# Distances stored step by step, and the slot embeddings taken earlier, in a gated stack with time warping

### Which function is being tuned?

```python
# layer 1: time warping of the context (small) onto the tokens (large)
D = sqrt(max(aa + bb - 2 * small @ large.T, 0))          # 1500 x 56 for each sequence
R[i, j] = D[i, j] + min(R[i-1, j], R[i, j-1], R[i-1, j-1])
path = backtrack(R)                                       # argmin of the three, from the corner
x = x + tanh(g_xattn[0]) * zeros.at[path_j].add(small[path_i])
# layer 2: soft mixture of 8 experts with 64 slots each
se = rms_norm(slot_embeds, gamma_slot)
logits = einsum('bsd,etd->bset', rms_norm(layernorm(x), gamma_x), se)
x = x + tanh(g_ffn[0]) * soft_moe(...)
# layer 3: linear of [x, mean of the context]; layer 4: top-2 mixture of 8 experts
```

### Which lines change?

`prod` is laid out with the step outside and the lane inside, where it had the lane outside and the step inside: the stores, the padding and the transposes' reads follow. The slot embeddings are loaded after unit 2 instead of 5, squared at unit 5 instead of 8, their scales made at unit 7 instead of 10, and they are scaled at unit 9 instead of 11. The warm-up matmuls at the start are 10 instead of 16. GpSimd's first squares no longer wait for the token sums `bb_up`.

```diff
-    START_WARM = 16
+    START_WARM = 10
-        prod = region_d[:, :].rearrange("p (l s) -> p l s", s=STEPS)
+        prod = region_d[:, :].rearrange("p (s l) -> p s l", l=P)
         def diagonal(q, c0, c1):
-            base = prod[0:N, lane(2 * q, c0), c0:c0 + 1]
+            base = prod[0:N, c0, lane(2 * q, c0):lane(2 * q, c0) + 1]
             return bass.AP(tensor=base.tensor, offset=base.offset,
-                           ap=[list(base.ap[0]), [LPB * STEPS, 2], [STEPS + 1, c1 - c0], [1, S]])
+                           ap=[list(base.ap[0]), [LPB, 2], [P + 1, c1 - c0], [P, S]])
-                if u == 5:
+                if u == 2:
                     sp.dma_start(se_n[:, :, :], slot_embeds...)
-            g.memset(prod[:, :, 0:C - 1], PAD_D2).then_inc(pads, 1)
-            g.memset(prod[:, :, S:STEPS], PAD_D2).then_inc(pads, 1)
-            g.memset(prod[:, 0:P:LPB, C - 1:S], PAD_D2).then_inc(pads, 1)
+            g.memset(prod[:, 0:C - 1, :], PAD_D2).then_inc(pads, 1)
+            g.memset(prod[:, S:STEPS, :], PAD_D2).then_inc(pads, 1)
+            g.memset(prod[:, C - 1:S, 0:P:LPB], PAD_D2).then_inc(pads, 1)
                 pool.wait_ge(ctx_part[u], 64)
-                if u == 0:
-                    pool.wait_ge(bb_up, TT)
-                if u == 8:
+                if u == 5:
                     act.wait_ge(se_in, 16)
                     ...
-                if u == 11:
+                if u == 9:
                     act.wait_ge(se_inv, 1)
                     ...
                     for s in range(s0, s1):
-                        last = T.transpose(bank(n % 3)[...], prod[0:N, :, s], ident[0:N, 0:N])
+                        last = T.transpose(bank(n % 3)[...], prod[0:N, s, :], ident[0:N, 0:N])
                 if u < UN:
                     add_squares(u)
-                if u == 10:
+                if u == 7:
                     slot_scales()
```

More of the change, by code:

```diff
@@ L745, in _ @@
                     for s in range(s0, s1):
-                        last = T.transpose(bank(n % 3)[:, (s - s0) * N:(s - s0 + 1) * N], prod[0:N, :, s],
+                        last = T.transpose(bank(n % 3)[:, (s - s0) * N:(s - s0 + 1) * N], prod[0:N, s, :],
                                            ident[0:N, 0:N])
```

### What does the profiler show before the change?

How to read it: one execution, slowest core, us unless ns; L and a number is a source line. 1 busy time by engine, 2 the same in 40 slices (tenths; PEclk the granted TensorE clock), 3 DMA queues, 4 the chain that set the end, 5 groups by cost and what they waited for, 6 DMA issues and landing times.

```text
span 305.9 us, 4350 instructions
## 1 busy us (share of the span) xinstructions
PE 232.1 (76%) x1372; PEld 148.6 (49%) x1372; DVE 195.4 (64%) x944; ACT 146.5 (48%) x299; POOL 35.2 (11%) x35
## 2 busy tenths in 40 slices
PE   7899977786666700000289989999998999999996
PEld 7565654443422300000179946323334867777885
DVE  7598889999999788888878769311222534231133
ACT  5677867576564600000408458655443167244330
POOL 7799900000010000000000000000000000000000
PEclk9999999999999965555599999999999599999999
DMA  5999525000000070000000000000000000000001
GB/s 155 229 209 243 128 65 209 3 0 0 1 1 0 1 274 0 1 0 1 0 2 3 2 0 0 0 2 0 0 2 1 0 0 3 0 0 2 0 0 32
DMA packets 17980, 12.02 MB, mean 39 GB/s; under 512 B 1693, under 2 KB 15782, under 8 KB 17958
## 3 DMA queue, kind: packets, MB, share of 16 engines
q1 hardware_dynamic: 17958, 11.75, 14.4%
HBM read 11.52 MB, written 0.23 MB: 38 GB/s over the span
## 4 chain that ended last, share of the span: by engine, by line
PE 47%; DVE 37%; SPq 5%; issue 4%; ACT 3%; DMA 2%; DVEq 0%
DVE region_w L1113 10%; PE ps L938 9%; PE ps L925 8%; DVE xsq_s L1134 6%; DVE xsq_s L1128 5%; PE ps L834 5%; PE ps L845 5%; SPq L365 5%; PE ps L770 4%; DVE xsq_s L1127 3%; DVE region_w L1105 3%; DVE region_x L1108 3%; DVE region_x L1097 2%; PE ps L866 2%; DMA ctx_n<-in_ctx_dram 2%
## 5 line engine op out<-in xcount | busy, mean ns | idle before, releaser
L759 PE MATMUL ps<-keys_x,ones 128*100 128x344 f32 x4 | 2.6, 802 | 44.1 <-ACT keys_x L559 44.1
L628 ACT ACTIVATE region_x<-ps,b_t 128x448 f32<-128x448 f32 x32 | 20.0, 634 | 23.6 <-PE ps L925 21.2
L938 PEld LDWEIGHTS ps<-region_w,region_x 128*128 128x128 f32 x256 | 29.6, 192 | 2.3 <-issue 2.0
L938 PE MATMUL ps<-region_w,region_x 128*128 128x128 f32 x256 | 29.7, 275 | 0.0
L443 POOL TENSOR_TENSOR region_x<-ctx_n 100x1280 f32<-100x1280 f32 x12 | 27.9, 2322 | 4.4 <-DVE bb_n L1043 2.9
L605 ACT ACTIVATE region_d<-ps,d_inv 128x512 f32<-128x512 f32 x32 | 20.2, 684 | 16.5 <-PE ps L834 16.5
L925 PE MATMUL ps<-xt_s,region_x 128*128 128x448 f32 x64 | 25.7, 545 | 0.4 <-ACT xt_s L469 0.4
L1113 DVE TENSOR_TENSOR_SCAN region_w<-region_x,region_w 128x100 f32<-128x100 f32 x50 | 21.3, 427 | 3.4 <-ACT region_w L529 1.0
L759 PEld LDWEIGHTS ps<-keys_x,ones 128*100 128x100 f32 x4 | 1.0, 276 | 44.8 <-issue 44.8
L1134 DVE CUSTOM_DVE_ANT_0 xsq_s<-xsq_s,region_x 128x101 f32<-128x101 f32 x70 | 18.6, 266 | 5.8 <-ACT region_x L546 1.9
L1128 DVE SCALAR_TENSOR_TENSOR xsq_s<-key,keys 128x100 f32<-128x100 f32 x70 | 21.9, 313 | 0.0
(11 more groups left out here) (186 smaller groups left out, 460.3 us busy)
## 6 DMA issues: line engine op xcount, KB each, us to landing
ctx_n<-in_ctx_dram SPq DMA_DIRECT2D x24, 240.0 KB
region_x<-in_L_ffn_W_dram SPq DMA_DIRECT2D x1, 2048.0 KB, 9.1
w_s<-in_L_ffn_w_dram SPq DMA_DIRECT2D x2, 256.0 KB, 4.2
ctx_n<-in_ctx_dram SPq DMA_DIRECT2D x24, 10.0 KB
se_n<-n_L_ffn_slot_embeds_dram SPq DMA_DIRECT2D x1, 256.0 KB, 5.9
x_s<-in_x_dram SPq DMA_DIRECT2D x2, 112.0 KB
out_dram<-x_s SPq DMA_DIRECT2D x4, 56.0 KB
wc_n<-in_L_xattn_W_dram SPq DMA_DIRECT2D x1, 128.0 KB
```

The costliest lines, as they stand in the source:

```text
L628: a.activation(tokens(ht_s[:, e % 2, q, :]), bank(n % 3)[:, 0:B * S].rearrange("p (b s) -> p b s", b=B), ACT.Gelu, bias=b1_t[:, n:n + 1]). ...
L938: last = T.matmul(dst, ht_s[:, e % 2, q, t * P:(t + 1) * P], ew2_s[:, e, q, :], start=(q == 0), stop=(q == Q - 1))
```

### What were the times without the change?

| | before |
|---|---|
| median of three runs | 307.9 us |
| lowest, highest | 304.83, 308.18 us |
| the profiled execution: its time, its span | 307.9 us, 305.9 us |
| PE busy | 232.1 us (76%) |
| DVE (VectorE) busy | 195.4 us (64%) |
| ACT (ScalarE) busy | 146.5 us (48%) |
| mean granted TensorE clock | 0.911 |

### What happened to the run time?

The kernel now needs 0.66% more time.

| | before | after |
|---|---|---|
| median of 20 runs | 306.08 us | 309.53 us |
| lowest, highest | 304.82, 308.65 us | 305.79, 312.62 us |
| the profiled execution: its time, its span | 307.9, 305.9 us | 309.79, 308.0 us |

The kernel became slower: ratio 1.0066, 95% interval 1.0039 to 1.0094. The medians lie 3.45 us apart, more than the ratio says, because the ratio leaves the most disturbed executions out and the changed kernel had more of those.

What follows compares the result with a forecast made beforehand. The context stage bounds the kernel up to 43 us, then VectorE's scan and key steps. Terms for the first distance transpose's start and end sum to about -0.5 us: 307.3 us expected, between 304.4 and 309.6.

Steps and rivals of the forecast that it cites:

- an earlier start of GpSimd: Start of the context stage: with first context slices landing at about 8.15 us, GpSimd starting earlier brings next to nothing.
- Warm-ups: Start of the kernel: six fewer TensorE warm-up matmuls, about 2.4 us, bring next to nothing, as TensorE waits for data.
- The strided stores: VectorE's distance stores, context stage: if 1.7 times slower, units take 2.9 us, adding 4 us: 312 us; over 1% slower: 0.10.
- The transposes' weight loads: Distance transposes: loads of 0.237 us against 0.141 contiguous; five stand ahead of the scans, about -0.2 to -0.4 us.
- The slot scales' move: End of the context stage: VectorE loses the slot scales and ScalarE's embedding rescaling moves away, -0.3 to -0.5 us.
- The earlier load of the slot embeddings: Context stage: TensorE's 0.41 us wait at unit 6 moves to unit 3 and may lengthen, 0 to +0.4 us.
- The scans and the key steps: After the context stage: VectorE's 70 dependent scan steps and 70 key steps follow, their instructions untouched by the change.

### Why was the prediction wrong?

**The direction.** It said 307.3 us, most likely no change beyond 1%, with about half a microsecond gained. Measured was a loss: ratio 1.0066 (1.0039 to 1.0094), medians 306.08 and 309.53 us. The loss is under 1%, but it goes the other way. That 309.53 us still lies just inside the stated 304.4 to 309.6 is luck: the forecast started from 307.9 us, the middle of three runs, and over 20 runs the kernel before takes 306.08.

**The failed step: an earlier start of GpSimd brings next to nothing.** It was judged only by what it could bring, not by what runs beside it. The main cause of the loss is this start. The wait for the token sums had kept GpSimd's squares (2.32 us each) behind VectorE's normalisations of the tokens. Without it two of the four normalisations last up to 2.35 us instead of 0.345, the first products start at 14.97 us instead of 11.52, and the first transpose of the distances, which the scans wait for, starts 4.2 us later. With the wait put back in the changed kernel this transpose came 3.2 us earlier; the median went from 3.45 to 2.0 us above that of the kernel before, though the ratio stayed at 1.0066. With 16 warm-ups in the changed kernel the times are clear: without the wait the ratio to before was 1.0145 (1.0064 to 1.0225, four runs), with it 1.0018 (0.9976 to 1.0060). Taken away from the kernel before, alone, the wait cost 3.2 us by the medians (ratio 1.0059, 1.0017 to 1.0100), of which the one profile shows 1.2 us before the scans. With a wait for the normalisations instead of the token sums GpSimd started early and nothing was lost (ratio 0.9966, 0.9922 to 1.0011).

The trace of the kernel before had a sign of this, 1.8 to 5.1 us:

```profile
1.84 1.60 POOL L417 MEMSET region_d<- 128x1792 f32 x1
...
2.61 2.44 DVE L1022 TENSOR_SCALAR key<-key_row,lane 128x100 f32<-128x100 f32 x1
...
3.38 1.60 POOL L418 MEMSET region_d<- 128x1792 f32 x1
```

This small VectorE instruction is of the same operation as the normalisations, which took 0.345 us for more values. It took 2.44 us and ended at 5.05 us, just behind GpSimd's second memset (4.98 us). No run has this instruction without the memsets beside it.

The Trainium skill states the rule, "SBUF — State Buffer", "Who interferes with whom": VectorE and GpSimd share a pair of SBUF ports, an exclusive lock for a whole instruction; `tensor_scalar` can ask for it, an instruction with two SBUF inputs contends with GpSimd's reads, `tensor_reduce` on trn2 never does. The traces agree on each: the normalisation is a `tensor_scalar` and stood for 2.35 us, the token sum has two SBUF inputs and stood for 2.39 us where GpSimd waited for the normalisations only, the reduce ran in 1.46 to 1.48 us beside the squares.

**Warm-ups.** The prediction had six fewer cost nothing, since data comes at about 8 us either way. Half right: with 16 in the changed kernel the scans began 0.7 us earlier in the profile, though four timed runs (median 309.13 us, ratio to before 1.0145) show no gain, and with the wait in place they may be worth 1.2 us, which the intervals don't settle. What it left out is the clock. In the changed kernel the first products took 1.94 us instead of 1.06, though the clock column reads 1.00 there; with 16 warm-ups the granted clock was 0.50, about 1.2 GHz, from 14 to 17 us. With this slow stretch the second unit's products start at 18.23 us, and without it, in the kernel before without the wait, at 15.97; from there to the last context transpose both take 22.3 us. So the slow stretch accounts for most of the gap between 3.5 us lost up to the last context unit in the one and 1.3 us in the other. That TensorE's pause for the tokens brings the stretch on is not shown: the kernel before without the wait had as long a pause (1.1 us of work from 9 to 13 us) and no slow stretch, and the kernel with the new layout alone had no longer pause than the kernel before and did have one.

**The strided stores.** The prediction named them as the way to lose, with a unit of 2.9 us on VectorE at a factor of 1.7, and 312 us. The direction was right and the size was not: 336 values took 747 ns instead of 505, a factor of 1.48. Two stores and the part of the reduce behind them then take 1.15 + 1.31 = 2.46 us, with the gap between units 2.50, as much as TensorE's unit. So the pace held, with VectorE out of slack, and only the last stores show: the way from the last context transpose to the first transpose of the distances is 6.0 to 6.1 us with the old layout and 6.8 to 7.1 us with the new one. The layout alone cost 1.2 us (ratio 1.0034, 1.0007 to 1.0062). The forecast's sum had nothing for them and should have had about +0.8 us at the end of the stage: this is its second failed term.

The Trainium skill's "Advanced Engine Details and Errata", "SBUF Cachelines", says that accesses that each meet another 16-byte line pay a penalty. The trace agrees for VectorE's writes (factor 1.48 at 512 bytes apart) and for TensorE's weight loads (237 ns at 280 bytes apart, 141 ns packed).

**What held.** The transposes' weight loads fell to 141 ns, and from the first transpose of the distances to the second scan of the chain it takes 1.91 us instead of 2.06: 0.15 us, where 0.2 to 0.4 were forecast. The slot scales' move is worth 0.24 us by one pair of profiles, where 0.3 to 0.5 were forecast. The earlier load of the slot embeddings moves a wait to unit 3 (0.8 and 1.1 us in the two kernels that had it with the wait in place), and the last context unit came 0 and 0.6 us late with it, where 0 to 0.4 were forecast. The scans and the key steps kept their durations.

**What stays open.** The single effects by medians (3.2 us for the lost wait, 1.2 for the layout, perhaps 1.2 for the warm-ups) add up to more than the 3.45 us of the whole, and runs of one kernel spread over 2 to 7 us. Which part of the spread belongs to the slow stretch at the start in each kernel can't be said from one profile each, nor what brings this stretch on.

### What carries over to other kernels?

A wait that looks superfluous by its data may keep two engines apart: before it is taken away, look at which instruction of the other engine then runs at the same time, and whether that one is on the chain. If it is, wait for that instruction and not for the last one behind it. A transposed layout moves the strided side from reader to writer; what counts is which of the two stands on the chain at the end of the stage and for how long, and here 0.15 us of faster reads stood against 0.8 us of slower stores.

### What did the runs show of the hardware that was not expected?

- A VectorE instruction of 0.345 us lasted 2.35 us beside GpSimd's 2.32 us squares, held to just behind the end of the squares and not slowed in proportion; the store with one input in PSUM (a pair 0.81 us) and the reduce (1.47 us) took as long beside the squares as after the last of them.
- In the stage around 240 us the granted clock fell to 0.50 for 0 to some 10 us; in the kernel before, where it was longest, TensorE was busy 2.3 to 3.0 us of every 3. From the soft mixture's first `y_t` copy (205.8 us before, 209.8 after, 206.8 with the wait back) to the gate logits it took 45.7, 43.8 and 42.5 us with the same instructions. The 20 runs of the kernel before fall into three groups, near 305.0, 306.1 and 308.1 us, about as far apart as these three lengths. So this stretch seems to be a large part of the spread between runs.
- The clock column can mislead near the start: TensorE's matmuls took twice their time from 13 to 17 us after the change, with a granted clock of 1.00 in the record.
